# A gated layer with routed experts: no pad stores, shorter gates, a written-out head, and low weight parts made on GpSimd

### Which function is being tuned?

```python
mod = (silu(c) @ wmod).reshape(2, 6, 1, 256)          # sa, ca, ga, sb, cb, gb
h = layernorm(x) * (1 + ca) + sa
# gated scan
xn = rmsnorm(h, w_mix)
g, v, d = xn @ Wg.T + bg, xn @ Wv.T + bv, xn @ Wd.T + bd
h = h + scan(state * (0.001 + 0.998 * sigmoid(d)) + sigmoid(g) * tanh(v))   # over the sequence
xn = rmsnorm(h, w_ffn)
h = h + (silu(xn @ W_gate.T) * (xn @ W_up.T)) @ W_out.T
x = x + clip_away_from_zero(ga, 0.25) * h
# experts
t = layernorm(x) * (1 + cb) + sb
scores = softmax(t @ router); w, idx = top_k(scores, 2)
y_e = (gelu(t @ w1[e]) * (t @ v1[e])) @ w2[e]
x = x + clip_away_from_zero(gb, 0.25) * (sum_k w[k] * y_idx[k] + bias)
```

### What was edited?

- The eight stores of empty rows at the end of the first stage are gone. A store of 1,024 rows (128 at the start of each region) clears the table early. The last tile of an expert now starts at the expert's last 128 rows, so it overlaps the tile before, and a mask takes out the rows that were done already.
- A tile's gate takes three operations in place of four; the product with the mask is one of them, and each sequence's half is chosen by one comparison with a product.
- The first steps of the pipeline are written out in an order of their own. ScalarE makes the first rows (scale and shift of the first norm); the modulation products are cut into finer pieces; h and xn are handed on tile by tile for the first block; the low part of the gate/up weights and the row copies move.
- At an expert change GpSimd makes the low part of the first layer's weights as well as of the second's.
- A tile's buffers wait for the accumulation four tiles back (their own slot), where they waited for the one two or three back.

```diff
-        def pad_experts(eng, experts):
-
-            eng.wait_ge(counted, 1)
-            for e in experts:
-                n = eng.value_load(counts_i[0:1, e:e + 1], min_val=0, max_val=T)
-                eng.dma_start(routed[bass.ds(n + e * REGION, P), :], pad_rows[:]).then_inc(pads_out, 16)
...
-            pad_experts(sp, range(0, E, 2))
-            sp.wait_ge(pads_out, E * 16)
...
-                pe.wait_ge(xn_r, q + 1)
                 wait_transpose(pe, "xn", q, c)
                 for i in range(TPB):
+                    if c == 0 and (q == 0 or i == 0):
+                        pe.wait_ge(xn_r, i + 1 if q == 0 else (q + 1) * TPB)
                     mm = pe.transpose(tp[c][:, i * P:(i + 1) * P], xn_sb[:, i, c * P:(c + 1) * P], ident)
                 mm.then_inc(xnT_t, 1)
...
                 if q == 0 and n == 0:
                     pe.wait_ge(w_lo[0], 1)
-                    pe.wait_ge(mod_rows, 3)
+                if q == 0 and n < 2:
+                    pe.wait_ge(first_r, 2 * n + 2)
+                if q == 0 and n == 2:
                     pe.wait_ge(rows_copied, 1)
+                if q == 0 and n == 3:
+                    pe.wait_ge(mod_rows, 1)
...
-            modulation(0, 0)
-            modulation(1, 0)
+            for b in range(B):
+                modulation(mod_ps(b, 1), b, D, 2 * D)
+                modulation(mod_ps(b, 0), b, 0, D)
             pe.wait_ge(wmod_in[1], 16)
-            for b, n in [(0, 1), (1, 1), (0, 2), (1, 2)]:
-                modulation(b, n)
-            for r in range(-1, 12):
+            for b in range(B):
+                modulation(ps[:, MOD_BANK[b, 1], :], b, BLK, 2 * BLK)
+            xn_transposes(0, 0)
+            xn_transposes(0, 1)
+            modulation(ps[:, MOD_BANK[0, 2], :], 0, 2 * BLK, 3 * BLK)
+            gvd(0, 0)
+            gvd(0, 1)
+            gvd(0, 2)
+            gvd(0, 3)
+            gvd(0, 4)
+            gvd(0, 5)
+            modulation(ps[:, MOD_BANK[1, 2], :], 1, 2 * BLK, 3 * BLK)
+            xn_transposes(1, 0)
+            xn_transposes(1, 1)
...
+            def first_rows(b):
+
+                if b == 0:
+                    act.wait_ge(small_ready, 1)
+                act.wait_ge(mod_mm, 2 * b + 1)
+                act.activation(mod[:, b, M_A1, :], mod_ps(b, 1), ACT.Identity, bias=ones_f[:, 0:1]).then_inc(first_r, 1)
+                act.wait_ge(mod_mm, 2 * b + 2)
+                act.activation(mod[:, b, M_S1, :], mod_ps(b, 0), ACT.Copy).then_inc(first_r, 1)
...
             def xn(q):
                 act.wait_ge(rms_r, q + 1)
                 if q >= 1:
                     act.wait_ge(xnT_t, q * KD)
                 for i in range(TPB):
-                    a = act.activation(xn_sb[:, i, :], h_sb[:, q % 2, i, :], ACT.Copy, scale=rms[:, i:i + 1])
-                a.then_inc(xn_r, 1)
+                    act.activation(xn_sb[:, i, :], h_sb[:, q % 2, i, :], ACT.Copy, scale=rms[:, i:i + 1]).then_inc(xn_r, 1)
...
+            first_rows(0)
             split_gvd()
-            for r in range(-1, 11):
+            front(0)
+            first_rows(1)
+            xn(0)
+            xn_hi(0, 0)
+            xn_hi(0, 1)
+            copy_rows()
+            gvd_activation(0, 0)
+            gvd_activation(0, 1)
+            front(1)
+            gvd_activation(0, 2)
+            gvd_activation(0, 3)
+            gvd_activation(0, 4)
+            gvd_activation(0, 5)
+            xn(1)
+            xn_hi(1, 0)
+            xn_hi(1, 1)
+            split_gu(0)
+            split_gu(1)
+            gvd_activation(1, 0)
+            middle(0)
+            gvd_activation(1, 1)
+            xn2(0)
...
                 v.wait_ge(xh, q + 1)
+                if q < B:
+                    v.wait_ge(first_r, 2 * q + 2)
                 for i in range(TPB):
-                    a = v.scalar_tensor_tensor(h_sb[:, q % 2, i, :], h_sb[:, q % 2, i, :], rstd[:, i:i + 1],
-                                               mod[:, q % 2, M_S1, :], ALU.mult, ALU.add)
-                a.then_inc(h_ready, 1)
+                    v.scalar_tensor_tensor(h_sb[:, q % 2, i, :], h_sb[:, q % 2, i, :], rstd[:, i:i + 1],
+                                           mod[:, q % 2, M_S1, :], ALU.mult, ALU.add).then_inc(h_ready, 1)
...
+            front_stats(0)
+            front_centre(0)
+            front_scale(0)
+            halve_biases()
+            split_gvd()
+            front_stats(1)
+            small_constants()
+            xn_lo(0, 0)
+            xn_lo(0, 1)
+            last_rows(0)
+            front_centre(1)
+            front_scale(1)
+            scan(0, 0)
+            scan(0, 1)
+            keep_last(0)
+            xn_lo(1, 0)
+            xn_lo(1, 1)
+            last_rows(1)
+            front_stats(2)
+            add_state(0, 0)
+            add_state(0, 1)
+            split_gu(0)
+            split_gu(1)
+            xn2_lo(0, 0)
+            xn2_lo(0, 1)
+            front_centre(2)
+            front_scale(2)
+            hidden(0, 0)
...
-            link(v.tensor_copy(counts[:], total))
-            v.tensor_copy(counts_i[:], counts[:]).then_inc(counted, 1)
...
+            link(v.tensor_tensor(tcol2[:, TAB_ROW:TAB_ROW + 1], tcol[:, 1:2], tcol[:, 0:1], ALU.min))
...
+            v.tensor_scalar(mask[:], tp[1][:, 0:P], cn[:, C_TILE:C_TILE + 1], None, ALU.is_le).then_inc(mask_r, 1)
...
+                g.dma_start(routed[0:E * REGION, :].rearrange("(e n) r -> n e r", e=E)[0:P],
+                            pad_rows[:].unsqueeze(1).to_broadcast([P, E, ROW])).then_inc(cleared, 16)
...
-        ALONE = 3
+        ALONE = 7
...
-                v.tensor_scalar(g[:, 1:2], tok, float(S), None, ALU.is_ge)
-                v.tensor_copy(g[:, 0:1], x_moe[:, t.slot, bass.ds(e + D, 1)]).then_inc(gate_steps, 1)
-                v.wait_ge(gate_steps, t.v * 2 + 1)
-                v.tensor_tensor(g[:, 2:3], g[:, 0:1], g[:, 1:2], ALU.mult).then_inc(gate_steps, 1)
-                v.wait_ge(gate_steps, t.v * 2 + 2)
-                v.tensor_tensor(g[:, 3:4], g[:, 0:1], g[:, 2:3], ALU.subtract)
-                if t.n >= ALONE:
-                    v.wait_ge(added, (t.v - ALONE + 1) * 16)
+                if t.n == 0:
+                    v.wait_ge(mask_r, 1)
+                v.tensor_scalar(g[:, 0:1], x_moe[:, t.slot, bass.ds(e + D, 1)], mask[:, bass.ds(t.v, 1)], None, ALU.mult)\
+                    .then_inc(gate_steps, 1)
+                v.wait_ge(gate_steps, t.v + 1)
+                v.tensor_scalar(g[:, 2:3], tok, float(S), g[:, 0:1], ALU.is_ge, ALU.mult)
+                v.tensor_scalar(g[:, 3:4], tok, float(S), g[:, 0:1], ALU.is_lt, ALU.mult)
+                if t.n >= SLOTS:
+                    v.wait_ge(added, (t.v - SLOTS + 1) * 16)
                 v.tensor_copy(tok_moe[:, t.slot, :], tok).then_inc(gates_r, 1)
...
-                if t.n >= 2:
-                    v.wait_ge(added, (t.v - 1) * 16)
+                if t.n >= SLOTS:
+                    v.wait_ge(added, (t.v - SLOTS + 1) * 16)
...
-                e = to_be_split(v, t)
                 multiply(t)
                 xT_rest(t.near(1))
                 gate_y(t.near(-1))
                 hidT_rest(t)
                 take_gates(t.near(1))
-                split_behind(v, e, t, split_w13_lo)
...
+            def split_lo(g, e, buf, t):
+                g.wait_ge(we_hi, 3)
+                split_w13_lo(g, e, buf)
+                split_w2_lo(g, e, buf)
...
-                split_behind(g, e, t, split_w2_lo)
+                split_behind(g, e, t, split_lo)
...
```

More of the change, by code:

```diff
@@ L94, in transpose_plan @@
     order = [(kind, r + o, c) for r in range(-2, NBLK + 6) for kind, o, c in step if on(r + o)]
+    for c in range(KD):
+        order.insert(order.index(("state", 0, 0)), order.pop(order.index(("xn", 1, c))))
     last, plan = {}, {}
@@ L132, in adaln_moe_kernel @@
         raw = at("raw", [P, 2 * EXPW], F32, base)
-        keep = ((C_N + B * 2 * D + P + E + ROW + 2) * 4 + 6 * 32 + 31) // 32 * 32
+        keep = ((C_N + B * 2 * D + P + P + ROW + 2) * 4 + 6 * 32 + 31) // 32 * 32
         top_at = nc.sbuf_usable_end // 32 * 32 - keep
@@ L139, in adaln_moe_kernel @@
         tab = at("tab", [P, P], I32)
-        counts_i = at("counts_i", [P, E], I32)
+        mask = at("mask", [P, P], F32)
         pad_rows = at("pad_rows", [P, ROW], F32)
@@ L237, in adaln_moe_kernel @@
         counts = at("counts", [P, E], F32)
+        lim = at("lim", [P, E + 1], F32)
+        lim_step = at("lim_step", [P, E], F32)
+        lim_jump = at("lim_jump", [P, E], F32)
+        over = at("over", [P, 2], F32)
+        over_b = at("over_b", [P, P], BF16)
         tiles_i = at("tiles_i", [P, E], I32)
@@ L295, in adaln_moe_kernel @@
         total_mm, tabs, tab_t, tab_ready = (sem(n) for n in ("total_mm", "tabs", "tab_t", "tab_ready"))
-        TABS = 11
+        TABS = 12
         slot_steps, marked = sem("slot_steps"), sem("marked")
-        counted, pads_out = sem("counted"), sem("pads_out")
```

(171 more changed lines are left out.)

41 lines of the change are left out of this document (9 added, 32 removed).

### What does the profiler show before the change?

The page is one execution under the profiler, slowest core; times in us unless marked ns, Lnnn a source line. Parts: engine busy times, 40 slices in busy tenths (PEclk is TensorE's granted clock), DMA queues, the critical chain, the costliest instruction groups (busy, mean ns, idle before and its releaser), DMA issues.

```text
span 906.3 us, 19914 instructions
## 1 busy us (share of the span) xinstructions
PE 826.3 (91%) x5017; PEld 732.0 (81%) x5018; DVE 582.8 (64%) x1637; ACT 369.7 (41%) x672; POOL 437.5 (48%) x443
## 2 busy tenths in 40 slices
PE   6799999999999985248999999999999999999994
PEld 2588898888989875237998989989889898999993
DVE  6768777888766665536566665575666656655553
ACT  3775656556474441212242242343422424222221
POOL 2343655868667775714434343343344434433433
PEclk9799999999999997569999999999999999999998
DMA  7111040212212114354224225242242222222221
GB/s 260 44 47 47 1 170 24 95 36 83 60 36 96 55 43 168 120 177 129 38 47 134 35 38 142 36 134 37 46 134 35 37 45 35 35 47 35 35 47 17
DMA packets 49207, 65.31 MB, mean 72 GB/s; under 512 B 4944, under 2 KB 43984, under 8 KB 49168
## 3 DMA queue, kind: packets, MB, share of 16 engines
q1 hardware_dynamic: 35200, 46.03, 17.3%
q0 software_dynamic: 13392, 18.27, 9.9%
q10 hardware_dynamic: 576, 0.54, 0.2%
HBM read 41.28 MB, written 23.54 MB: 72 GB/s over the span
## 4 chain that ended last, share of the span: by engine, by line
PE 85%; DVE 5%; issue 3%; ACT 2%; DMA 2%; POOL 1%; SPq 1%; DVEq 0%; ACTq 0%; POOLq 0%
PE ps L1381 14%; PE ps L1383 14%; PE ps L1382 14%; PE ps L464 10%; PE ps L466 10%; PE ps L465 10%; PE ps L1414 5%; PE ps L556 2%; PE ps L1390 2%; DMA out_rows<-y_moe,tok_moe 1%; PE ps L1429 1%; PE ps L546 1%; PE ps L1428 1%; PE ps L506 1%; ACT squares L670 1%
## 5 line engine op out<-in xcount | busy, mean ns | idle before, releaser
L1381 PE MATMUL ps<-w_moe_hi,xT_moe_hi 128*128 x426 | 167.7, 394 | 1.4 <-DVE xT_moe_lo L1513 1.4
L1568 POOL TENSOR_TENSOR y_moe<-y_moe 128x256 f32<-128x256 f32 x71 | 52.0, 732 | 240.5 <-DVE y_moe L1531 240.5
L1383 PE MATMUL ps<-w_moe_lo,xT_moe_hi 128*128 x426 | 161.9, 380 | 0.0
L1382 PE MATMUL ps<-w_moe_hi,xT_moe_lo 128*128 x426 | 161.5, 379 | 0.0
L1574 POOL DMA_INDIRECT out_rows<-y_moe,tok_moe x71 | 111.2, 1566 | 33.9 <-issue 33.6
L1472 ACT ACTIVATE hidT_hi<-ps 128x768 fp32r<-128x768 f32 x71 | 57.8, 815 | 166.0 <-PE ps L1414 166.0
L1466 ACT ACTIVATE gelu_moe<-ps 128x704 f32<-128x704 f32 x71 | 53.9, 759 | 134.9 <-PE ps L1383 134.9
L1381 PE MATMUL ps<-w_moe_hi,hidT_hi 128*128 x355 | 105.8, 298 | 2.3 <-issue 2.3
L1383 PE MATMUL ps<-w_moe_lo,hidT_hi 128*128 x355 | 100.4, 283 | 0.0
L1382 PE MATMUL ps<-w_moe_hi,hidT_lo 128*128 x355 | 99.8, 281 | 0.0
L1531 DVE SCALAR_TENSOR_TENSOR y_moe<-ps,gate_moe,gates 128x256 f32<-128x256 f32 x142 | 62.1, 479 | 51.4 <-PE ps L1429 48.5
(11 more groups left out here) (196 smaller groups left out, 1976.3 us busy)
## 6 DMA issues: line engine op xcount, KB each, us to landing
raw<-in_w SPq DMA_DIRECT2D x8, 1408.0 KB
x_moe<-routed SPq DMA_DIRECT2D x74, 132.5 KB, 2.2
raw<-in_w SPq DMA_DIRECT2D x8, 640.0 KB
x_sb<-in_x SPq DMA_DIRECT2D x8, 512.0 KB, 3.7
x_again<-in_x SPq DMA_DIRECT2D x8, 512.0 KB
out_rows<-x_again SPq DMA_DIRECT2D x8, 512.0 KB
gu_raw<-in_gu_t SPq DMA_DIRECT2D x1, 1536.0 KB, 7.5
out_rows<-y_moe,tok_moe POOLq DMA_INDIRECT x71, 4.2
```

Of the source, the lines that this page charges most:

```text
L1381: pe.matmul(dst, a_hi, b_hi, start=first, stop=False)
L1382: pe.matmul(dst, a_lo, b_hi, start=False, stop=False)
L1383: return pe.matmul(dst, a_hi, b_lo, start=False, stop=last)
```

### How fast was the old version?

| | |
|---|---|
| median of 3 runs | 901.48 us (899.79 to 902.45) |
| the profiled execution's own time | 908.07 us |
| its span | 906.3 us |
| TensorE busy | 826.3 us (91%) |
| TensorE busy between 500 and 900 us | 387.8 us (97%) |
| VectorE busy | 582.8 us (64%) |
| GpSimd busy | 437.5 us (48%) |
| ScalarE busy | 369.7 us (41%) |
| granted TensorE clock, mean | 0.958 |
| first stage, seam, expert stage | 0 to 376 us, 376 to 396 us, 396 to 906 us |

### Did it help?

Faster: a run takes 1.8% less time than it did.

The changed kernel takes 885.04 us (median; 884.36 to 885.56 over four runs) against 900.94 us for the kernel before on the same chip, a ratio of 0.9822 (95% interval 0.9806 to 0.9838): 15.9 us less. Its profiled execution took 885.43 us with a span of 883.6 us. The profiled execution of before had taken 908.07 us, so the two spans differ by 22.7 us, 7 us more than the runs do; where those 7 us lie is a matter of the experiments.

A forecast was written before the change was run, and what follows sets the result against it. The prediction took TensorE, busy 91% of the span, to set the end, so only its idle time counts: 901.5 - 6 (head) - 1.5 (seam) - 2 (expert changes) = 892 us, 884 to 899 at 8 in 10.

The forecast's parts named there:

- the head: Kernel start, up to the second block's first product: reordered first steps fill TensorE's idle time, gaining 6 us (3 to 9).
- the seam: End of the first stage: SyncE no longer waits for the pad stores, landing at 390.70 us; 1.5 us gain.
- Expert changes: Six changes: VectorE's low split goes, at most 8 us; gates held beside GpSimd give most back; 2 us gain.
- My strongest case for the other side: Expert changes: gates held twice per change, 3.2 to 3.5 us each, bringing about 911 us; slower given 0.07.

### Why was the prediction right in direction and range, and wrong in three of its terms?

**Outcome.** The forecast was 892 us with a range of 884 to 899 us; measured were 885.04 us, 15.9 us less than before, not 9.5 us less. The main cause is that VectorE no longer makes a low weight part (3.16 us) at six expert changes, in front of the product hid_moe that TensorE waits for: with the first layer's low parts put back on VectorE the kernel took 892.51 us, 7.5 us more. Next come the gates, which GpSimd's subtraction no longer holds: the new gates by themselves brought the kernel before to 897.22 us, 3.4 us less by medians and 4.2 us by ratio. The reordered head by itself brought it to 897.37 us, 4.2 us less. Together 15.1 us by medians, or 13.9 us of 16.0 us by the ratios; the rest is about the size of the intervals. That 892 us came as near as 7 us is in part luck: the head and the seam were put 3.3 us too high together, which took back a part of the 9 us that the expert stage was put too low.

**Expert changes: 2 us forecast, about 7.5 us measured, and 4 us more from the gates. This is the step that failed.** I had read that a VectorE operation on 128x1 stood for 4.46 us while GpSimd subtracted for 4.07 us, and concluded that any VectorE operation from SBUF to SBUF stands still beside GpSimd, so that the new gates would be held each time and give most of the gain of up to 8 us back. The trace row told more than I took from it: the operation held was a TENSOR_TENSOR, with two tiles in SBUF, and the gates of the changed kernel are TENSOR_SCALAR operations, with one tile and a scalar per partition. In the changed kernel they run in 0.20 to 0.21 us each in the midst of GpSimd's subtraction, which takes 10.4 us at the change looked at, a little more than the 9.8 us reckoned. With the old form put back into the changed kernel, a one-tile operation took 0.20 us and the two-tile one right behind it 4.95 us; the whole kernel took 912.07 us. The number of tiles is not the whole of it, though: in the first stage of the changed kernel two operations with one SBUF tile were held too. A TENSOR_SCALAR of 128x512 took 2.35 us beside a GpSimd operation (0.43 us elsewhere), and a cast of 128x8 took 1.23 us (0.17 us elsewhere).

```profile
116.99 2.40 POOL L1353 TENSOR_TENSOR x_again<-x_again,mod 128x1024 f32<-128x1024 f32 x1
117.33 2.35 DVE L1036 TENSOR_SCALAR dec_sb<-dec_sb 128x512 f32<-128x512 f32 x1
...
301.10 1.29 POOL L1333 TENSOR_TENSOR hid_lo<-hf_sb,hid_hi 128x512 fp32r<-128x512 f32 x1 [1.01 <-ACT hid_hi L794]
301.19 1.23 DVE L1154 CAST seen_b<-seen 128x8 bf16<-128x8 f32 x1
```

The Trainium skill, in "SBUF — State Buffer", section "SBUF: two separate sides", says that the port pair shared by the two engines is an exclusive lock, wanted by a VectorE operation in a 2-port performance mode or by one with two SBUF inputs, the latter against a GpSimd operation that reads SBUF. By that rule the traces agree for the gates, at 0.2 us and 4.95 us. Whether the two held operations with one tile ran in such a mode, no trace here shows.

So the gate's rewriting is what makes the move pay, and it is no matter of one operation less. My strongest case for the other side had the gates held twice per change, for 3.2 to 3.5 us each, and came to about 911 us; with the old gates the kernel takes 912.07 us. The kind of hold was right and belonged to another kernel, but the nearness of the two numbers is chance. The terms that I gave (4 us at six changes more than before, 3 us of head and 1.5 us of seam less) add up to 921 us or more, and in the trace a gate is held once per change, for about 5 us.

**The first expert change, which I had left out.** The kernel before lost time there as well: its gate product was held 4.46 us by GpSimd's subtraction, and tile 2 came 10.56 us after tile 1 in place of some 6.8 us. The row stood in the forecast as evidence for a danger, but it was also a cost that the change removes: with nothing but the new gates, tile 2 came 6.76 us after tile 1.

**The waits for accumulations, not priced at all.** GpSimd now subtracts for some 10 us on end at a change, and the additions queue behind it. With waits that look only two and three tiles back the changed kernel took 909.09 us, VectorE standing 6.51 us for a landing. With four back the copy that stood does not wait, and TensorE has one wait of 1.0 us for hid_moe left, though GpSimd itself still waits 42.2 us for landings, in 20 waits. Neither the new gates nor the new waits can be left out: with only one of the two the changed kernel is 8 to 11 us slower than the kernel before.

**Head: 6 us forecast, 4.2 us measured.** The direction and the mechanism were right, the second block's product starts 7.8 us earlier. I had taken TensorE for nearly idle in the 8.7 us between the start of the second block's mean squares and its product, and taken off a little for what follows. But TensorE worked 3.4 us in this gap (3.43 us busy from 32 to 41 us), with transposes that have to be done in either order, so no more than 5.3 us of it was idle. The lead shrinks as soon as VectorE becomes the engine that is waited for: from 47 to 56 us the chain runs through the third block's norm and the second block's scan, and 3.2 us of the lead are left when that scan is done (55.47 us against 58.67 us in a kernel with the old head). In the new order a part of that norm meets GpSimd: its four operations take 2.75 us there and 1.72 us with the old head, so 1.0 us of the lead goes to a hold of the same kind as at the gates. At the last block it is 4.0 us.

**Seam: 1.5 us forecast, nothing measured for the pad stores.** The forecast took the landing of the stores at 390.70 us for the end of the seam. With the stores put back into the changed kernel it took 884.79 us, no more than without. The start of the expert stage came 0.4 us sooner behind the last block than with the new head alone, and that with the stores as well as without; what gave it was not tried. In that trace and in two others the four stores of SyncE are issued within 4.2 us, more than 5 us before GpSimd's last scatter; only the first profiled execution of before, itself 7 us longer than the median run, had stretched them to 13.22 us. The same execution was 4.5 us late at the last block's transposes (361.71 us against 357.19 us in a second trace with the same head) and lost 2.2 us more from there to tile 0's product in the expert stage (41.0 us against 38.8 us), nearly the whole of its 7 us. What stretched it is open. A warning was at hand: its own time stood in the table.

**What stays open.** The first product of the expert stage runs at half clock for a while; in the changed kernel the granted clock is 0.59 from 386 to 388 us and 1.00 after, while with the low parts on VectorE it is still 0.50 until 390 us, at the same start. Tile 0's product is 1.3 us apart by it (390.38 against 391.64 us). The other traces fall in the same two groups: from the last block's transposes to tile 0's product it is 37.3 to 37.6 us in the four kernels whose low parts are made on GpSimd, and 38.7 to 38.9 us in the three with them on VectorE, the first trace of before left aside. So some 1.2 us of the 7.5 us of the move arise here and not at the expert changes, and the move bears on a tile at which nothing of it has run yet. It was not tried what sets it.

### What carries over to other kernels?

Before moving work to GpSimd, list the VectorE operations that will run beside it, and look in a trace for how long each form takes while GpSimd works: a gate of 128x1 with two SBUF tiles stood 4.95 us, one with a tile and a per-partition scalar took 0.20 us, and putting the old form back cost 27 us once the work was on GpSimd (in the kernel before, rewriting it was worth 3.4 us). One tile alone is no warrant: a TENSOR_SCALAR of 128x512 took 2.35 us in place of 0.43 us. Work moved to an engine that also issues transfers delays these by the whole length of the work, so the waits for them must reach back as far (24 us in the changed kernel). And where a profiled execution is longer than the runs, as here by 7 us, a rare row in it (13.22 us for four stores) should not carry a term of the sum until a second trace shows it too.

### What did the runs show of the hardware?

- The hold reaches past the GpSimd instruction that was running when it began: with the old gates the two-tile gate operation that started at 465.98 us, some 0.8 us before the end of GpSimd's second piece, ended at 470.93 us, after the third piece and the addition of 128x256 that followed (to 470.89 us). It was so at all six changes (4.92 to 5.02 us). Back-to-back work on GpSimd left it no opening.
- A hold can be on record before the GpSimd instruction is: in the kernel before, the gate operation held for 4.46 us starts at 413.60 us and the subtraction at 413.96 us.
- VectorE operations that read PSUM and one SBUF tile were not slowed beside GpSimd: in the changed kernel the product of 128x704 took 0.88 us at 457.39 us, inside GpSimd's 6.99 us, as anywhere else. Operations from SBUF to SBUF were held in some forms (SCALAR_TENSOR_TENSOR of 128x256 at 1.51 us in place of 0.48 us, TENSOR_SCALAR of 128x512 at 2.35 us in place of 0.43 us) and not in others (TENSOR_SCALAR of 128x1 at 0.2 us).
- A long stall of TensorE costs more than its length. After one of 3.11 us, in the kernel with the old gates, the granted clock was 0.79 from 474 to 480 us, a part of it at the half clock of 1.2 GHz. With the old waits and a stall of 4.3 us it was 0.72 over the same 6 us, while the changed kernel, which does not stall there, keeps 1.00. With the old gates the waits for hid_moe grew by 18.2 us and the time by 27.0 us, with the old waits by 16.2 us and 24.1 us. Stalls of 1.0 us left the clock at 1.00 (455 to 470 us, low parts on VectorE).
- An indirect accumulation of one tile landed 7.8 us after the start of its issue in one case, in a stretch where the DMA engines were full, and after 3.9 us in the median.
